# Expert outputs added to the output in DRAM by indirect accumulating transfers, in place of a gather stage at the end

### What is the reference?

```python
out = _swiglu(x, shared_gate_up, shared_down)              # I = 938
logits = jnp.einsum('bsd,ed->bse', x, gate_weight)
probs = jax.nn.softmax(logits.astype(jnp.float32), axis=-1)
top_p, sel = jax.lax.top_k(probs, TOPK)                    # TOPK = 2 of E = 8
top_p = top_p / (jnp.sum(top_p, axis=-1, keepdims=True) + 1e-08)
cw = jnp.sum(top_p[..., None] * jax.nn.one_hot(sel, E, dtype=top_p.dtype), axis=2)
for e in range(E):
    y = _swiglu(x, experts_gate_up[e], experts_down[e])
    out = out + cw[..., e:e + 1] * y
```

### Which lines change?

The router writes, beside the slots, a tag for each token and choice: its weight and its token number, 8 bytes. GpSimd scatters the tags into `tags_in` in DRAM (64 indirect transfers) ahead of the 64 of the rows; slots that nobody uses keep a tag of weight zero and a row past the end of `out`. All tags are loaded to SBUF once. ScalarE scales a run's rows by their weights as it copies them out of PSUM, and GpSimd adds them to `out` in DRAM with two indirect accumulating transfers a run, one after the other. The shared expert's sums with the residual are stored to `out` by ScalarE during the shared chunks. The gather stage is gone, and `slots_out` with it.

```diff
+                sp.dma_start(tags_in, g.pad_tags).then_inc(pads_in, 16)
...
                 for n in range(TOPK):
-                    do(dve.tensor_tensor(weight[:, n, :], best[:, n, :, 0], denom[:, :], ALU.mult))
+                    do(dve.tensor_tensor(tags[:, n, :, 0].bitcast(F32), best[:, n, :, 0], denom[:, :], ALU.mult))
+                    do(dve.tensor_copy(tags[:, n, :, 1], g.const[:, C_TOKEN:C_TOKEN + TILES]))
...
                 for u in range(len(DOWN_GROUPS)):
                     weights.load_down(sp, g, 1, first, u)
+                sp.wait_ge(tags_sent, TILES * TOPK * 16)
+                sp.dma_start(tag[:, :, :], tags_in.rearrange("(s p) w -> p s w", p=P)).then_inc(tag_in, 16)
                 sp.wait_ge(sent, TILES * TOPK * 16)
...
             def _(pool):
                 for t in range(TILES):
                     for n in range(TOPK):
+                        pool.indirect_dma_start(out=tags_in, out_offset=bass.IndirectOffsetOnAxis(
+                            ap=slot[:, n, t:t + 1], axis=0), in_=tags[:, n, t, :], in_offset=None).then_inc(tags_sent, 16)
+                for t in range(TILES):
+                    for n in range(TOPK):
                         pool.indirect_dma_start(out=slots_in, out_offset=bass.IndirectOffsetOnAxis(
                             ap=slot[:, n, t:t + 1], axis=0), in_=g.v[:, t, :], in_offset=None).then_inc(sent, 16)
+                pool.wait_ge(tag_in, 16 + START)
+                pool.wait_ge(stored, CHUNKS * 16 + START)
+                for run in range(ROUTED):
+                    if run:
+                        pool.wait_ge(y_out, run * RPT * 16)
+                    pool.tensor_copy(share[:, :], tag[:, ds(run * RPT, RPT), 0].bitcast(F32)).then_inc(tag_ready, 1)
+                    pool.tensor_copy(token[:, :], tag[:, ds(run * RPT, RPT), 1]).then_inc(tag_ready, 1)
+                    pool.wait_ge(tag_ready, run * 2 + 2 + START)
+                    pool.wait_ge(y_ready, run * RPT + RPT + START)
+                    for j in range(RPT):
+                        if j:
+                            pool.wait_ge(y_out, (run * RPT + j) * 16)
+                        pool.indirect_dma_start(out=g.out, out_offset=bass.IndirectOffsetOnAxis(
+                            ap=token[:, j:j + 1], axis=0), in_=y[:, j, :], in_offset=None, compute_op=ALU.add)                            .then_inc(y_out, 16)
+                pool.wait_ge(y_out, ROUTED * RPT * 16)
...
                 def outputs(i):
-                    act.wait_ge(y_out, (i - CHUNKS) * 16 + START)
+                    act.wait_ge(tag_ready, (i - CHUNKS) * 2 + 1 + START)
                     act.wait_ge(y_ps, y_tiles(i + 1) + START)
-                    act.activation(y[:, :, :], ps_y[:, 0:RPT, :], ACT.Copy).then_inc(y_read, 1)
-                    act.wait_ge(y_read, y_reads(i + 1) + START)
-                    act.dma_start(slots_out[ds((i - CHUNKS) * RT, RT), :].rearrange("(t p) n -> p t n", p=P), y[:, :, :])\
-                       .then_inc(y_out, 16)
+                    for j in range(RPT):
+                        act.activation(y[:, j, :], ps_y[:, j, :], ACT.Copy, scale=share[:, j:j + 1]).then_inc(y_ready, 1)
+
+                def store_shared(chunk):
+                    act.wait_ge(y_read, y_reads(chunk + 1) + START)
+                    act.dma_start(g.out[chunk * CT:(chunk + 1) * CT, :].rearrange("(t p) n -> p t n", p=P),
+                                  g.x[:, chunk * TPC:(chunk + 1) * TPC, :]).then_inc(stored, 16)
...
                     for j in range(tokens(i) // P):
-                        if j % 2 == 0:
-                            pe.wait_ge(y_read, y_reads(i) - (1 - j // 2 if tokens(i) == CT else 0) + START)
+                        if j % 2 == 0 and tokens(i) == CT:
+                            pe.wait_ge(y_read, y_reads(i) - (1 - j // 2) + START)
+                        if j == 0 and tokens(i) == RT:
+                            pe.wait_ge(y_read, y_reads(CHUNKS) + START)
+                            pe.wait_ge(y_ready, (i - CHUNKS) * RPT + START)
...
-def moe_combine(nc, g, sem, slots_out, slot, weight):
...
+        "pad_tags": np.stack([np.zeros(MOE_ROWS), TOK + np.arange(MOE_ROWS) % P], 1).astype(np.int32),
...
-    names["out"] = nc.dram_tensor("out", (TOK, D), F32, kind="ExternalOutput").ap()
+    names["out"] = nc.dram_tensor("out", (TOK + P, D), F32, kind="ExternalOutput").ap()
```

More of the change, by code:

```diff
@@ L10 @@
 BF16 = mybir.dt.bfloat16
+I32 = mybir.dt.int32
 ALU = mybir.AluOpType
@@ L40 @@
 C_TILE = 1028
-C_END = 1068
+C_TOKEN = 1068
+C_END = 1100
 def host_constants():
@@ L65, in host_constants @@
     c[:, C_TILE:C_TILE + ROUTED] = np.arange(ROUTED)
+    c[:, C_TOKEN:C_TOKEN + TILES] = np.arange(TILES)[None, :] * P + i[:, None]
     return c
@@ L1587, in phase_moe @@
     slots_in = nc.dram_tensor("slots_in", (MOE_ROWS, D), F32, kind="Internal").ap()
-    slots_out = nc.dram_tensor("slots_out", (MOE_ROWS, D), F32, kind="Internal").ap()
+    tags_in = nc.dram_tensor("tags_in", (MOE_ROWS, 2), I32, kind="Internal").ap()
     with ExitStack() as ctx:
@@ L1592, in phase_moe @@
         slot = keep("slot", [P, TOPK, TILES], mybir.dt.int32)
-        weight = keep("weight", [P, TOPK, TILES])
+        tags = keep("tags", [P, TOPK, TILES, 2], I32)
         experts = keep("experts", [P, ROUTED], mybir.dt.int32)
@@ L1596, in phase_moe @@
         weights = Weights(keep, sem)
[L1597 to L1600, removed]
+        moe_norm(nc, g, sem, weights, slots_in, tags_in, logits)
+        moe_route(nc, g, sem, weights, logits, slot, tags, experts)
+        moe_experts(nc, g, sem, weights, slots_in, tags_in, slot, tags, experts)
 class Weights:
@@ L1644, in split_up_low, with moe_norm @@
                           ALU.subtract).then_inc(self.up_lo, 1)
-def moe_norm(nc, g, sem, weights, slots_in, logits):
+def moe_norm(nc, g, sem, weights, slots_in, tags_in, logits):
     with ExitStack() as ctx:
@@ L1663, in moe_norm @@
         zero_out = sem("moe_zero_out")
+        pads_in = sem("moe_pads_in")
         kept = sem("moe_xn_kept")
@@ L1682, in _ @@
                 sp.wait_ge(zero_out, ROUTED * 16 + START)
+                sp.wait_ge(pads_in, 16 + START)
             @block.gpsimd
@@ L1763, in _, with moe_route @@
                 in_pairs(pe, step)
-def moe_route(nc, g, sem, weights, logits, slot, weight, experts):
+def moe_route(nc, g, sem, weights, logits, slot, tags, experts):
     with ExitStack() as ctx:
@@ L1888, in _, with moe_experts @@
                 pe.matmul(ps_count[:, :, :], ones[:, :], member[:, :, :], start=True, stop=True).then_inc(rank_ps, 1)
-def moe_experts(nc, g, sem, weights, slots_in, slots_out, slot, experts):
+def moe_experts(nc, g, sem, weights, slots_in, tags_in, slot, tags, experts):
     with ExitStack() as ctx:
@@ L1908, in moe_experts @@
         y = sb("moe_y", [P, RPT, D])
+        tag = sb("moe_tag", [P, ROUTED * RPT, 2], I32)
+        share = sb("moe_share", [P, RPT])
+        token = sb("moe_token", [P, RPT], I32)
         ident = g.const[:, C_IDENT:C_IDENT + P]
@@ L1927, in moe_experts @@
         sent = sem.from_zero("rows_sent")
-        y_out = sem("ex_y_out")
+        tags_sent = sem.from_zero("tags_sent")
+        tag_in = sem("ex_tag_in")
+        tag_ready = sem("ex_tag_ready")
+        y_ready = sem("ex_y_ready")
+        y_out = sem.from_zero("ex_y_out")
+        stored = sem("ex_stored")
         def tokens(i):
@@ L1936, in y_reads @@
         def y_reads(i):
-            return i * 2 if isinstance(i, int) and i <= CHUNKS else i + CHUNKS
+            return i * 2
         sem.start()
@@ L2065, in _ @@
                     step(i)
+                    store_shared(i - 1)
                 step(CHUNKS - 1, up_next=1)
+                store_shared(CHUNKS - 2)
                 step(CHUNKS, up=1, down=1, up_next=2)
+                store_shared(CHUNKS - 1)
                 with act.Fori(CHUNKS + 1, RUNS - 1) as i:
@@ L2072, in _ @@
                 outputs(RUNS - 1)
-                act.wait_ge(y_out, ROUTED * 16 + START)
+                act.wait_ge(stored, CHUNKS * 16 + START)
             @block.tensor
@@ L2205, in program @@
     g.w_down = names["w_down"]
+    g.pad_tags = names["pad_tags"]
     g.out = names["out"]
@@ L2269 @@
              for n, v in arrays.items()}
-    names["out"] = nc.dram_tensor("out", (TOK, D), F32, kind="ExternalOutput").ap()
+    names["out"] = nc.dram_tensor("out", (TOK + P, D), F32, kind="ExternalOutput").ap()
     program(nc, names)
     result = run_bass_kernel_spmd(nc, [{f"in_{n}": v for n, v in arrays.items()}], core_ids=[0])
-    return result.results[0]["out"].reshape(BATCH, SEQ, D)
+    return result.results[0]["out"][:TOK].reshape(BATCH, SEQ, D)
```

### What did one profiled run look like?

One profiled execution on the slowest core, in us unless ns is written; L12 is line 12 of the kernel. 1 busy time (PEld: TensorE's weight loads), 2 busy tenths in 40 slices (PEclk: granted clock), 3 DMA queues, 4 the chain that ended last, 5 costly groups with the idle time before them and its releaser, 6 DMA issues. The chain is left out here.

```text
span 2724.7 us, 48102 instructions
## 1 busy us (share of the span) xinstructions
PE 2316.6 (85%) x15160; PEld 1663.2 (61%) x15160; DVE 1855.6 (68%) x4223; ACT 1446.8 (53%) x3253; POOL 574.8 (21%) x739
## 2 busy tenths in 40 slices
PE   6699999999999975787566868999999999999960
PEld 5543333333333334676352766888999999999960
DVE  5499899889899706775638364333777777777753
ACT  3328788778788753443302023222667776777640
POOL 0001111111111114776516426200000000000016
PEclk9869999999999967889678958999999999999985
DMA  4541221221221010000020053101466566556635
GB/s 172 171 58 25 33 40 25 39 34 25 38 35 25 2 53 16 15 15 1 7 31 0 0 195 109 54 16 57 147 205 198 185 201 205 196 186 202 205 107 152
DMA packets 147132, 237.21 MB, mean 87 GB/s; under 512 B 14208, under 2 KB 82832, under 8 KB 143808
## 3 DMA queue, kind: packets, MB, share of 16 engines
q1 hardware_dynamic: 125904, 204.45, 26.9%
q0 software_dynamic: 6144, 16.79, 1.9%
q10 hardware_dynamic: 14960, 14.42, 1.5%
HBM read 174.69 MB, written 49.81 MB: 82 GB/s over the span
## 5 line engine op out<-in xcount | busy, mean ns | idle before, releaser
L711 ACT ACTIVATE probs<-ps_s 128x512 f32<-128x512 f32 (+3 forms) x1240 | 578.3, 534 | 176.3 <-PE ps_s L788 166.5
L645 DVE TENSOR_REDUCE maxes<-ps_m 128x1 f32<-128x512 f32 x768 | 481.4, 682 | 0.0
L769 PE MATMUL ps_m<-k_stack,q_stack 48*128 48x512 f32 (+3 forms) x1280 | 449.7, 442 | 22.9 <-DMA k_stack<-q_k_hi 18.6
L788 PE MATMUL ps_s<-q_stack,k_stack 50*128 50x512 f32 (+3 forms) x1240 | 415.3, 424 | 28.0 <-ACT probs L711 19.4
L788 PEld LDWEIGHTS ps_s<-q_stack,k_stack 50*128 50x128 f32 x1240 | 202.3, 189 | 356.2 <-ACT probs L711 331.4
L803 PE MATMUL ps_o<-probs,v_stack 128*32 128x512 f32 (+3 forms) x2560 | 334.7, 562 | 11.3 <-ACT o_sb L719 9.0
L2049 ACT ACTIVATE moe_silu<-ex_ps_g 128x256 f32<-128x256 f32 (+3 forms) x376 | 157.9, 420 | 317.9 <-PE ex_ps_u L142 188.1
L641 DVE CUSTOM_DVE_ANT_0 max_out<-ps_m,const 128x512 f32<-128x512 f32 (+3 forms) x512 | 237.7, 486 | 53.3 <-PE ps_m L769 42.0
L616 POOL TENSOR_SCALAR_AFFINE_SELECT probs<-probs 128x128 f32<-128x128 f32 (+1 forms) x320 | 116.2, 363 | 740.7 <-ACT probs L711 740.7
L140 PE MATMUL ex_ps_y<-moe_dnh,moe_hh 128*128 128x256 f32 (+1 forms) x880 | 271.2, 308 | 0.0
L1999 DVE TENSOR_TENSOR moe_h<-moe_silu,ex_ps_u 128x256 f32<-128x256 f32 (+1 forms) x329 | 153.2, 466 | 157.1 <-ACT moe_silu L2049 153.6
(11 more groups left out here) (237 smaller groups left out, 4947.3 us busy)
## 6 DMA issues: line engine op xcount, KB each, us to landing
moe_up<-in_w_up SPq DMA_DIRECT2D x80, 768.0 KB, 6.4
moe_up<-in_w_up SPq DMA_DIRECT2D x40, 512.0 KB, 6.4
moe_dn<-in_w_down SPq DMA_DIRECT2D x40, 512.0 KB, 3.7
moe_dn<-in_w_down SPq DMA_DIRECT2D x40, 384.0 KB, 3.1
slots_in<-moe_zero SPq DMA_DIRECT2D x39, 256.0 KB, 2.1
moe_rows<-slots_in SPq DMA_DIRECT2D x39, 256.0 KB, 5.5
slots_out<-moe_y ACTq DMA_DIRECT2D x39, 256.0 KB, 6.5
q_k_hi<-qkh SPq DMA_DIRECT2D x8, 1024.0 KB, 4.2
```

The source lines that it names most:

```text
L645: dve.reduce_max(out, scored, AX.X).then_inc(max_used, 1)
L711: act.activation(probs[:, n % (3 * TPC), q0:], bank_of_score(n)[:, q0:], ACT.Exp, scale=SCALE)\
L769: pe.matmul(bank(("max", i * PT + x))[:, 0:w], q_st[u][at:at + STACK, t * P:(t + 1) * P], k_st[u][at:at + STACK, c * CT:c * CT + w], start ...
L788: pe.matmul(bank_of_score(n)[:, q0:], k_st[u][at:at + SCORED, kt * P:(kt + 1) * P], q_st[u][at:at + SCORED, c * CT + q0:(c + 1) * CT], sta ...
```

### What were the times without the change?

| what | value |
|---|---|
| time, median of 3 runs | 2719.94 us (2715.96 to 2727.27) |
| the profiled execution | 2726.43 us, its span 2724.7 us |
| TensorE busy | 2316.6 us (85%) |
| VectorE busy | 1855.6 us (68%) |
| ScalarE busy | 1446.8 us (53%) |
| GpSimd busy | 574.8 us (21%) |
| HBM read and written | 174.69 MB and 49.81 MB |

### What was predicted before the run?

TensorE was taken to bound the routed runs, whose time was left unchanged. From 2720 us, 78 us saved at the end and 4 us added for tag load and router gave 2646 us, range 2632 to 2715.

### Faster or slower?

Faster: a run takes 3.6% less time than it did.

The changed kernel took 2621.76 us (median of 4 runs, 2621.16 to 2635.46) against 2722.24 us (4 runs, 2715.96 to 2727.27) for the kernel before on the same chip: ratio 0.9644, 95% interval 0.9606 to 0.9682. Its profiled execution took 2621.94 us with a span of 2620.2 us.

A forecast was written before the change was run, and what follows sets the result against it.

The forecast's parts named there:

- The end: Behind the last result copy: 89.5 us give way to two accumulating transfers and an end, about 11 us, saving 78 us.
- The chain of a run fits: Each routed run: scaling, two transfers and copying the next tags need about 17 us, just under 18.2, so TensorE doesn't wait.
- the sign: Whole kernel: faster by over 0.5% chance 0.80, within 0.5% 0.05, slower by over 0.5% 0.15.
- bad case: Routed runs: transfers of 10 us or more make the serial work 23 us or more; 39 waits of 5 us, about 2840 us.
- The runs keep their 18.2 us: Routed runs: TensorE, busy 691 of 700 us, sets the pace; 18.2 us a run stays, with no gain or loss counted.
- The allowance of 4 us: Before and at the first routed run: 4 us added for loading all tags (9984 pieces of 8 bytes) and small router additions.

### Why was the prediction right in its way and wrong in its size?

**The main cause.** The change takes the gather stage off the end of the kernel. From the start of the last result copy to the end of the span it was 90.1 us and is 13.6 us: 76.5 of the 100 us. The second cause is that ScalarE no longer waits for its copy and issues a store in each run: the 38 periods between first and last copy fell from 691.0 to 672.4 us, 18.6 us. With that one store issued by SyncE in the kernel before, its wait with it, and nothing else changed, the runs fell to 672.5 us and the median from 2720.59 to 2706.11 us; with a plain store put back on ScalarE in the changed kernel, the runs rose to 699.7 us. The two make 95.1 us, less 1.2 us ahead of the first run; what remains to the measured 98 to 100 us is within the 20 us over which executions of either kernel spread in stages that the change leaves alone.

**The end: right.** The prediction replaced 89.5 us behind the last copy by two accumulating transfers of 4 to 5 us and 1 us for the end, 11 us in all, and counted 78 us saved. There are 12.7 us behind the copies. The transfers are a little quicker than it took (3.9 us from one to the next). The end takes 4.4 us and not 1: when the last transfer has landed, GpSimd still spends 3.98 us in the DRAIN instruction that ends its program. With plain transfers in place of the adding ones the two landed 2.4 us sooner and the DRAIN took 6.43 us, so nothing was saved.

**The chain of a run fits: right, though the chain was put too long.** The prediction put scaling, two transfers and the next tags at 17 us of 18.2 and feared a transfer of 10 us. It took the 6.5 us landing of the plain store of 256 KB, issued by ScalarE beneath the weight loads, for each of the two transfers of 128 KB. The chain measured 11.7 us: a transfer with its issue takes 4 to 5.6 us beneath the loads. That it does decide the sign was shown by sending each transfer twice: the time from one run to the next rose from 17.69 to 22.55 us and the time of the kernel to 2815.8 us (one run), slower than before, near the 2840 us that the prediction gave for its bad case.

**The runs keep their 18.2 us: wrong, and this is the step that failed.** The prediction said that TensorE bounds the runs, with 691 of 700 us busy, and carried the period of 18.2 us (the time from one run to the next) over unchanged; its sum had no term for the runs. The profile before showed 8.5 us of TensorE's idle time in 700, and the diff took something off the very place that caused it: on ScalarE, between the copy of a run's result and the first silu of the next up product, a wait for that copy and a DMA issue of 0.38 us. They held the silu back by 0.58 us and TensorE by 0.49 us in each run. The 8.5 us would still have been too little: the view counts 0.23 us of each stop as idle, while the starts of the matmuls around it show 0.50 us lost. Worked out from those starts, the term that was put at nothing would have been 38 x 0.50, about 19 us, and the forecast 2627 us.

**The allowance of 4 us: too large.** The prediction set it aside for the load of all tags, 9984 pieces of 8 bytes, and for the router. The 64 scatters of tags were to put off the scatter of the rows by 81 us, hidden ahead of the first run. They put it off by 86 us (counted from the start of the expert part) and were hidden: the last scatter of rows was issued at 1801.5 us. The load of the tags was issued at 1841.4 us and landed 13.9 us later, ahead of the first routed rows, which are asked for at 1869.5. From the start of the expert part to the first result copy the kernel needs 1.2 us more than before.

**The range: its low end was too near.** It went 14 us below the forecast and 69 above. Executions of one and the same kernel spread over 20 us here, and the early stages alone ended between 1555.2 and 1573.3 us in seven executions, so even a sum that hits would have had little room in 14 us.

### What carries over to other kernels?

When a change takes an instruction away, look at what stood behind it in that engine's order, and whether the bounding engine waits there: an issue of 0.38 us on ScalarE, with the wait for a copy ahead of it, cost TensorE 0.49 us in each run, and moving both to SyncE was worth 14 us by itself. The busy share can hide a part of what the bounding engine has to give. It read 98.8% here, 8.5 us idle in 700, and the runs gave 18.6 of 691 us; the distances between the starts of the matmuls around a stop show the whole loss. A stage that only gathers and adds can go beneath the matmuls if the serial chain that replaces it is shorter than one period (the time from one run to the next); work out that margin (here 6.0 us of 17.7), as past it every run pays: with four transfers a run in place of two, each took 22.55 us.

### What did the runs show of the hardware that had not been expected?

- An indirect transfer of 128 rows of 1 KB that adds into DRAM took GpSimd 1.56 us to issue against 0.96 us for the same one without adding, and 3.89 against 2.67 us from one to the next with nothing else in flight. Beneath the weight loads the difference was smaller: landing in 4.2 us (median) adding and 3.8 us plain, from the start of the issue.
- The idle time before an instruction can be put down to the wrong one: the 0.74 us before the first silu carried TensorE's name in the kernel before, and went to 0.16 us when ScalarE's own DMA issue was moved away.
- GpSimd's closing DRAIN took 3.98 us behind the last accumulating transfer, which had landed by then, and 6.43 us behind a plain one. The last 4.4 us of the changed kernel are this instruction and the end.
- The view's idle time of TensorE before a matmul was 0.23 us where the starts show 0.50 us lost.
- The attention stage ended between 983.2 and 998.6 us in seven executions, with the code there the same.
